# Small attention: row maximum subtracted in PSUM by VectorE, one 512-wide exponential for each half

### What is the reference?

```
B, S, D = x.shape            # 64, 128, 128
dk = D // N_HEADS            # 16
h = _layernorm(x, ln1_g, ln1_b)
q = (h @ wq + bq).reshape(B, S, N_HEADS, dk)
k = (h @ wk + bk).reshape(B, S, N_HEADS, dk)
v = (h @ wv + bv).reshape(B, S, N_HEADS, dk)
scores = jnp.einsum('bqhd,bkhd->bhqk', q, k) / np.sqrt(dk)
attn = jax.nn.softmax(scores, axis=-1)
ctx = jnp.einsum('bhqk,bkhd->bqhd', attn, v).reshape(B, S, D)
x = x + ctx @ wo + bo
```

### What was edited?

VectorE no longer makes negated maxima. After the reduction and the drain it subtracts the maxima from the scores where they lie in PSUM, 128x512 in one instruction with the maximum of each head repeated over 128 columns, and no longer waits for d_exp before it. ScalarE takes one exponential of 128x512 for a half, with the scale and no bias, where it took four of 128x128. The values computed are the same.

```
     wait(dve, d_s, 2 * j + h + 1)
     dve.tensor_reduce(mx[:, m], heads4(C[h]), X, ALU.max)
     dve.drain()
-    wait(dve, d_exp, 2 * j + h - 1)
-    dve.tensor_scalar(negm[:, m], mx[:, m], -DK ** -0.5, None, ALU.mult).then_inc(d_neg, 1)
+    dve.tensor_tensor(heads4(C[h]), heads4(C[h]), mx[:, m].unsqueeze(2).broadcast_to([P, 4, P]),
+                      ALU.subtract).then_inc(d_neg, 1)
...
     wait(act, d_neg, 2 * j + h + 1)
-    for k in range(4):
-        c = 4 * h + k
-        last = act.activation(prob2[:, par % 2, c, :], C[h][:, k * P:k * P + P], ACT.Exp, bias=negm[:, c:c + 1],
-                              scale=DK ** -0.5)
-    last.then_inc(d_exp, 1)
+    act.activation(prob2[:, par % 2, 4 * h:4 * h + 4, :].rearrange("p a b -> p (a b)"), C[h][:], ACT.Exp,
+                   scale=DK ** -0.5).then_inc(d_exp, 1)
```

### What does the profiler show before the change?

How to read it: one execution, slowest core, us unless ns; L and a number is a source line. 1 busy time by engine, 2 the same in 40 slices (tenths; PEclk the granted TensorE clock), 3 DMA queues, 4 the chain that set the end, 5 groups by cost and what they waited for, 6 DMA issues and landing times.

```text
span 2133.9 us, 44239 instructions
## 1 busy us (share of the span) xinstructions
PE 1751.7 (82%) x10679; PEld 1415.1 (66%) x10680; DVE 1572.1 (74%) x3921; ACT 1083.1 (51%) x3254; POOL 1227.5 (58%) x1885
## 2 busy tenths in 40 slices
PE   4999999999998487777777776779999998405887
PEld 2999999999997354545454544648778777304776
DVE  6777777777776799999999996668787775502554
ACT  1666666666665233333333333238888887103554
POOL 2445555555553276767676765047777775175555
PEclk8999999999999599999999997889999999557999
DMA  3000000000000900000000000000000000212330
GB/s 125 1 0 0 0 0 0 0 0 0 0 0 2 149 1 1 1 0 0 0 0 0 0 1 6 1 0 12 10 10 10 15 10 16 90 40 42 48 47 18
DMA packets 53555, 34.86 MB, mean 16 GB/s; under 512 B 10403, under 2 KB 49471, under 8 KB 53367
## 3 DMA queue, kind: packets, MB, share of 16 engines
q1 hardware_dynamic: 41226, 27.99, 5.6%
q0 software_dynamic: 12272, 6.22, 2.2%
HBM read 19.00 MB, written 17.86 MB: 17 GB/s over the span
## 4 chain that ended last, share of the span: by engine, by line
PE 37%; POOL 16%; issue 16%; DVE 11%; POOLq 9%; DVEq 7%; ACT 1%; ACTq 1%; DMA 1%; SPq 1%
POOL parts L603 11%; PE bank L292 9%; PE bank L1521 6%; PE bank L1545 5%; PE bank L1508 5%; DVE parts L1123 3%; PE bank L1553 3%; POOL sorted_x L664 2%; POOLq L538 2%; POOLq L633 2%; DVEq L1121 2%; DVEq L1265 1%; DVE arena L1119 1%; POOLq L654 1%; DVEq L1270 1%
## 5 line engine op out<-in xcount | busy, mean ns | idle before, releaser
L292 PE MATMUL bank<-parts 128*128 128x512 f32 x2304 | 636.3, 412 | 133.0 <-POOL parts L603 130.3
L292 PEld LDWEIGHTS bank<-parts 128*128 128x128 f32 x2304 | 407.2, 190 | 309.1 <-POOL parts L603 235.9
L603 POOL TENSOR_TENSOR parts<-arena,parts 128x512 fp32r<-128x512 f32 x256 | 397.1, 1551 | 199.0 <-DVE parts L1123 199.0
L1344 ACT ACTIVATE arena<-bank,vecT 128x512 f32<-128x512 f32 x256 | 174.6, 688 | 308.6 <-PE bank L292 303.0
L1123 DVE CAST parts<-arena 128x512 fp32r<-128x512 f32 x256 | 260.3, 1017 | 35.9 <-PE bank L292 5.8
L1119 DVE TENSOR_TENSOR arena<-arena 128x512 f32<-128x512 f32 x256 | 239.2, 934 | 7.7 <-issue 3.8
L1303 ACT ACTIVATE arena<-bank,small 128x128 f32<-128x128 f32 x512 | 180.2, 377 | 81.4 <-DVE small L1026 81.4
L1408 ACT ACTIVATE arena<-bank,small 128x128 f32<-128x128 f32 x512 | 146.3, 369 | 28.0 <-issue 19.3
L676 POOL DMA_INDIRECT out<-arena x71 | 110.1, 1551 | 82.2 <-DVE arena L1281 79.1
L1310 ACT ACTIVATE arena<-bank 128x512 f32<-128x512 f32 x128 | 76.5, 598 | 150.1 <-PE bank L292 145.3
L537 POOL TENSOR_SCALAR small<-small 128x1 f32<-128x1 f32 x192 | 42.9, 223 | 166.3 <-DVE small L1011 160.5
(11 more groups left out here) (338 smaller groups left out, 3672.6 us busy)
## 6 DMA issues: line engine op xcount, KB each, us to landing
sorted_x<-empty SPq DMA_DIRECT2D x1, 4579.5 KB, 35.9
arena<-sorted_x SPq DMA_DIRECT2D x71, 64.5 KB, 1.8
out<-big SPq DMA_DIRECT2D x16, 256.0 KB, 2.3
big<-in_L_ffn_w SPq DMA_DIRECT2D x1, 2048.0 KB, 9.6
con<-in_constants SPq DMA_DIRECT2D x1, 1731.5 KB, 7.4
out<-arena POOLq DMA_INDIRECT x71
sorted_x<-wide,arena POOLq DMA_INDIRECT x64, 2.3
arena<-in_L_ffn_W SPq DMA_DIRECT2D x1, 1023.0 KB
```

Of the source, the lines that this page charges most:

```text
L292: last = eng.matmul(dst, lhs[a], rhs[b], start=start and k == 0, stop=stop and k == 2)
L603: pool.tensor_tensor(hid_lo[:, c % 4], hid[:, c % 4], hid_hi[:, c % 4].bitcast(F32), ALU.subtract).then_inc(lo_ready, 1)
L1344: act.activation(hid[:, c % 4], ring[c % 4][:], ACT.Gelu, bias=fb1[:, c:c + 1]).then_inc(gelu_done, 1)
```

### How long did it take before?

| what | before |
|---|---|
| time, median of 3 runs | 2135.77 us (2134.78 to 2136.92) |
| span of the profiled execution | 2133.9 us |
| busy over the whole span | PE 82%, DVE 74%, POOL 58%, ACT 51% |
| busy in 1500 to 1600 us, inside the small attention | PE 97.81, ACT 85.55, DVE 79.69, POOL 78.42 of 100 us |
| granted TensorE clock in 1500 to 1600 us | 1.00 |

### Faster or slower?

Change in run time: +0.51%.

| what | before | after |
|---|---|---|
| time, median of 5 runs each, taken side by side | 2136.92 us (2134.78 to 2141.38) | 2148.08 us (2146.95 to 2152.87) |
| ratio | | 1.0051, 95% interval 1.0036 to 1.0066 |
| span of the profiled execution | 2133.9 us | 2146.5 us |
| busy in 1500 to 1600 us | PE 97.81, ACT 85.55, DVE 79.69, POOL 78.42 | PE 95.35, ACT 65.61, DVE 84.74, POOL 71.36 |
| granted TensorE clock in 1500 to 1600 us | 1.00 | 0.98 |

The kernel became slower by 0.5%, 11 us, where 54 us had been forecast. Of the 12.6 us between the two profiled executions 10.5 us lie in the small attention: from the first VectorE instruction of that stage to the end of the last it took 416.6 us before and 427.1 us after. The other 2 us lie ahead of the stage, where the two kernels are the same.

The account below looks back on a forecast made before the run. The prediction took VectorE, about full in the small attention, as the bound: 2135.8 us plus 64 for the subtraction minus 10 for the dropped wait and slack gave about 2190 us, range 2168 to 2208.

Parts of the forecast that it names:

- The price of the subtraction: Small attention, VectorE: a 0.69 us subtraction replaces a 193 ns multiplication, adding 0.50 us a half, 64 us in 64 steps.
- VectorE is full, so more work on it shows: Small attention: VectorE, busy about 80%, hardly waits (0.9 us in 200 for scores), so added work is not hidden.
- the prediction's 6.03 us: Length of one small-attention step before the change, taken from 33 steps in 200 us.
- ScalarE's gain counts for nothing: Small attention: four overlapping 369 ns exponentials become one pass, but ScalarE does not set the step; credited nothing.
- About 0.1 us a step for the dropped wait on d_exp: VectorE, gap ahead of L1205 (7.4 us over 66): about 0.1 us a step comes off the subtraction's cost.
- the 0.15 us credited as all that VectorE would get back: Small attention, each step: the dropped d_exp wait plus a little true slack, as ahead of L1210; 10 us in all.
- forecast 0.85 us a step: Small attention: 1.0 us a step more for the subtraction, less about 0.15 us a step given back.

### Why was the prediction wrong in size, and right in direction?

The main cause of the measured outcome: the change puts about 0.9 us a step onto VectorE, which sets the step after it, but VectorE gets about 0.64 us of it back in the same step. A gap of 0.25 us ahead of a later instruction disappears behind the longer subtraction, and 0.26 us that VectorE lost at two of its instructions while GpSimd was working on the same memory are lost no more. The small attention has 64 steps; each grew from 6.07 to 6.32 us, and the kernel from 2136.92 to 2148.08 us.

- *The price of the subtraction, 0.69 us for 128x512 in the place of 0.19 us.* Right: it took 700 ns. From start to start it added 0.50 us in the first half of a step and 0.40 us in the second, not 0.50 us twice.
- *VectorE is full, so more work on it shows.* Right for the kernel after: a second reduction of the same size in each half took the kernel to 2223.18 us, 0.59 us for each of the 128 passes. It was not the whole truth for the kernel before, as the third miss below says. TensorE, busy for 97.81 of 100 us before the change, does not set the step: with a pass of GpSimd cut (the second miss) a step took 5.80 us with the same TensorE work. A step before was 6.07 us and not the prediction's 6.03 us, and nothing hangs on that.
- *ScalarE's gain counts for nothing.* Right. With the subtraction and four exponentials the kernel took 2147.82 us; with one exponential for a half and no subtraction (nor any maximum in use) it took 2134.83 us. In both cases ScalarE's time went over into waiting.
- *About 0.1 us a step for the dropped wait on d_exp (the semaphore that the exponentials raise).* Right in size: the two stretches from the row maxima to the instruction behind them became 0.08 us shorter in all. No run takes this wait out alone.
- *The step that failed: the 0.15 us credited as all that VectorE would get back.* VectorE got back about 0.64 us of the 0.89 us that the subtraction added from start to start: 0.25 and 0.26 us in the two misses below, and 0.13 us in small pieces, the 0.08 us of the line above among them. The prediction read the gaps between VectorE's instructions as a fixed part of each step, and the durations of the other instructions as given. Neither was fixed.

The first miss is the gap ahead of L1238, VectorE's addition of the residual. That instruction stands behind four waits with computed values, two instructions after the subtraction. Where a short multiplication was in the place of the subtraction, the waits left VectorE standing still for 0.14 us; behind the long subtraction they are prepared while it works. From L1231, the instruction between the two, to L1238 it took 0.32 us from start to start before and 0.07 us after. With the subtraction cut to 64 columns of each head, 0.43 us long, the stretch from it to L1238 took 0.52 us, no more than the 0.54 us from the 0.17 us instruction before. The Trainium skill says in "Perfetto Trace Analysis", section "Sequencer Loop", that the sequencer pushes engine instructions into a queue and carries out control instructions itself. The trace agrees, since the gap goes from 0.14 us to none without any change to the four waits ahead of L1238.

The second miss is the contention with GpSimd. VectorE's two normalizations took 492 ns (L1210) and 448 ns (L1212) before the change, and the prediction left them at that. They take 342 and 341 ns after. In 26 of the 33 steps between 1500 and 1700 us L1210 began, before the change, while GpSimd was in a pass over the same memory (SBUF, on the chip), and ended 0.07 to 0.09 us after that pass or the one behind it had. "SBUF — State Buffer" of the Trainium skill, section "Who interferes with whom", says that VectorE in some forms of instruction and GpSimd share a pair of ports that one of them holds for a whole instruction while the other is blocked. The trace agrees: in those 26 steps VectorE's ends follow GpSimd's, whenever it began, and in the other seven L1210 takes 0.34 us. With GpSimd's long pass cut from 1.04 to 0.30 us (heads 4 to 7 then lack most keys) the kernel before took 2121.09 us and its step 5.80 us, 0.26 us less, all of it between the first of the two normalizations and the statistics behind the second (L1009). The kernel after, cut in the same way, took 2149.31 us, as if nothing had been cut. The whole kernel before shows it too: where VectorE once came late and did not meet GpSimd's pass for six steps, four of them took 23.0 us, against 24.3 us for four steps with the meeting. So the subtraction costs 28 us where there is no such meeting, and 11 us where it ends one.

The third follows from this: VectorE hardly waited for anyone before the change, and yet its work did not fill the step. VectorE's own step, without the blocking, was 5.80 us, and a step took 6.07 us while neither VectorE nor GpSimd waited on a semaphore of the other for more than a few hundredths of a microsecond. GpSimd lost time in turn. From L629, a small addition on GpSimd that ran beside VectorE's long pass L1224 (its half of the masked keys), to GpSimd's next instruction it took 0.60 us before and 0.29 us after, so that GpSimd's own step before was about 5.75 us. With half of the subtraction VectorE's own step comes to 5.91 us (6.05 less the 0.14 us that L1210 and L1212 still lose), GpSimd lost 0.32 us at another small instruction (L632, 1050 ns against 727 ns with the whole subtraction), and the step was 6.05 us, GpSimd again without any wait for VectorE. So in both kernels the step is longer than the work of either engine, by what the two take from each other, and no wait shows it. Which of the two sets the pace, and why it came to 6.05 to 6.07 us both times, stays open.

Of the forecast 0.85 us a step, then, 0.26 us remained. Over the 51 steps in the middle of the stage that is 12.8 us (309.5 to 322.3 us); the first six steps added 1.6 us and the last six gave back 4.1 us, which makes 10.3 us. Why the last six gave back that much stays open.

### What carries over to other kernels?

An engine that shows no waits can still get time back. The gaps between its instructions are no fixed price: here one in which waits were prepared disappeared behind a longer instruction. Durations are no fixed price either: look whether the same instruction is shorter elsewhere in the trace, and what the neighbour on the same memory was doing there, as work that pushes two engines apart can pay for part of itself. A test is one more pass of the same size: if the second costs in full what the first did not, the first was paid from something that is now spent.

### What did the runs show of the hardware that was not expected?

- The blocking goes both ways, and no view of waits shows it. GpSimd's L629 on 128x1 took 542 ns before (0.22 us in the steps in which the engines did not meet) and 221 ns after; in the timeline before it ended 0.08 us after VectorE's L1224:

```profile
1602.37 0.68 DVE L1224 TENSOR_TENSOR arena<-arena,con 128x512 f32<-128x512 f32 x1
1602.52 0.61 POOL L629 TENSOR_SCALAR small<-small 128x1 f32<-128x1 f32 x1
```

- A subtraction in place in PSUM, 128x512 with a repeated operand, costs 700 ns, as much as a reduction that only reads the bank (688 ns); 128x256 costs 433 ns.
- With half of the subtraction on VectorE in place of the multiplication, and one wide exponential for a half, the kernel was 0.23% faster than before (ratio 0.9966 to 0.9987), although VectorE did more. The wide exponential alone, without any subtraction, left the time as it was (0.9986 to 1.0005).
